# A transformer block in one kernel: products without a reader in TensorE's gaps, and a new order of the first bodies

### What does this kernel compute?

```python
mod = (_silu(L0_c) @ L0_wmod).reshape(16, 6, 1, -1)
sa, ca, ga, sb, cb, gb = (mod[:, i] for i in range(6))
ga, gb = (2 * (g >= 0) - 1) * jnp.maximum(jnp.abs(g), 0.25)        # for each of the two
h = _layernorm(x) * (1 + ca) + sa
q, k, v = h @ wq.T + bq, h @ wk.T + bk, h @ wv.T + bv              # 16 heads of 8
p = softmax(q @ k.T * scale + window_bias)                        # |i - j| <= 32
x = x + ga * ((p @ v) @ wo.T + bo)
h = _layernorm(x) * (1 + cb) + sb
scores = softmax(h @ gate_w.T)                                    # 8 experts
top, sel = top_k(scores, 2)
routed = sum over e in sel: (silu(h * top_e @ w1[e]) * (h * top_e @ w3[e])) @ w2[e]
shared = (silu(h @ w1s) * (h @ w3s)) @ w2s
x = x + gb * (routed + shared)
```

### Which lines change?

Three things are in the diff. TensorE gets 121 products: 14 of the identity with itself at the very start, and 107 (`warm`) of query weights with the weights, 384 columns each, in 25 places up to `scores(1, 14)`; they write to PSUM bank A, and nobody reads it before the first expert overwrites it. The lists of the first bodies get a new order on all engines (a part of it is shown). Some steps of the start move into these lists: the split of the expert weights, the clearing of the queries' second half, the first gates and bias rows; the GpSimd cast `ones_q(1)` moves ahead of the first layer norm.

```diff
+            def warm(count):
+                for i in range(count):
+                    mm(ps["A"][:, 0:3 * D], wqh[:, 0, :], wqh[:].rearrange("p k d -> p (k d)"), start=True, stop=True)
+
+            pe.wait_ge(cst, IDENT)
+            for i in range(14):
+                mm(ps["A"][:, 0:128], ident[:], ident[:], start=True, stop=True)
             pe.wait_ge(w_in, 112)
+            pe.wait_ge(s_wh, 1)
             pe.wait_ge(s_sl, 1)
...
+            warm(3)
             pe.wait_ge(s_md, 1)
-            pe.wait_ge(cst, IDENT)
             flip(0, l1, ln1, "M1")
             pe.wait_ge(s_wl, 1)
+            warm(4)
             project_q(0)
             project_k(0)
-            project_v(0)
 
             def fill():
 
+                warm(8)
+                project_v(0)
                 scores(0, 0)
                 scores(0, 1)
+                warm(8)
                 scores(0, 2)
+                warm(3)
                 scores(0, 3)
+                flip(1, l1, ln1, "M1")
+                warm(3)
                 scores(0, 4)
-                flip(1, l1, ln1, "M1")
+                warm(6)
                 scores(0, 5)
                 project_q(1)
+                project_k(1)
                 scores(0, 6)
-                project_k(1)
+                warm(5)
+                scores(0, 7)
+                scores(0, 8)
+                warm(3)
+                scores(0, 9)
...
+                scores(1, 13)
+                warm(7)
+                scores(1, 14)
                 values(1, 6)
                 values(1, 7)
-                scores(1, 12)
-                scores(1, 13)
-                scores(1, 14)
-                project_v(2)
+                values(1, 8)
                 router_t(0)
                 scores(1, 15)
+                expert(0, 0)
                 scores(2, 0)
-                values(1, 8)
+                scores(2, 1)
                 turn_sums(1)
-                scores(2, 1)
+                project_v(2)
...
-                expert(0, 0)
                 scores(2, 5)
```

```diff
 (SyncE, start)
-            put_q(0, 0)
-            put_ql(0, 0)
-            put_k(0, 0)
-            put_kl(0, 0)
-            sp.wait_ge(s_mw, 32)
-            load_bias(0)
-            sp.wait_ge(z_in[0], 1)
-            load_q(0, 0, 0)
-            load_k(0, 0, 0)
-            load_ga(0)
-            load_gb(0)
-            load_bias(1)
-            sp.wait_ge(z_in[1], 1)
-            load_q(0, 1, 0)
-            load_k(0, 1, 0)
...
+                put_rows()
+                put_q(0, 0)
+                put_ql(0, 0)
+                put_k(0, 0)
+                put_kl(0, 0)
+                load_q(0, 0, 0)
+                load_k(0, 0, 0)
+                load_bias(0)
+                load_ga(0)
+                load_q(0, 1, 0)
+                load_k(0, 1, 0)
+                load_gb(0)
+                load_bias(1)
```

More of the change, by code:

```diff
@@ L299, in load_bias @@
                     sp.wait_ge(xb_d, b)
+                else:
+                    sp.wait_ge(s_mw, 32)
                 sp.dma_start(brow[:], b_scr[bass.ds(b, 1)].to_broadcast([128, D])).then_inc(b_in, 16)
             def load_ga(b):
-                if not seq_is(b, 0):
+                if b > 0:
                     sp.wait_ge(wg_d, b)
+                else:
+                    sp.wait_ge(s_mw, 32)
                 sp.dma_start(arow[:], m_scr[bass.ds(b, 1), 0, :].to_broadcast([128, D])).then_inc(a_in, 16)
             def load_gb(b):
-                if not seq_is(b, 0):
+                if b > 0:
                     sp.wait_ge(f_d, b)
+                else:
+                    sp.wait_ge(s_mw, 32)
                 sp.dma_start(grow[:], m_scr[bass.ds(b, 1), 1, :].to_broadcast([128, D])).then_inc(g_in, 16)
@@ L353, in load_q @@
                     sp.wait_ge(sc_mm, NMB * b - HB if h == 0 else NMB * b)
+                else:
+                    sp.wait_ge(z_in[h], 1)
                 sp.wait_ge(q_scr_w, 48 * b + 48)
@@ L364, in load_k @@
                     sp.wait_ge(sc_mm, NMB * b - HB if h == 0 else NMB * b)
+                else:
+                    sp.wait_ge(z_in[0], 1)
                 sp.wait_ge(k_scr_w, 48 * b + 48)
@@ L412, in store, with put_rows @@
                 sp.dma_start(out[bass.ds(b, 1)].rearrange("o (a p) d -> p (o a) d", p=128), yt[:]).then_inc(out_d, 16)
+            def put_rows():
+                sp.wait_ge(s_mr, 1)
+                sp.dma_start(m_scr, mrow[:, 0:2]).then_inc(s_mw, 16)
+                sp.dma_start(b_scr, mrow[:, 2]).then_inc(s_mw, 16)
             load_x(0)
@@ L448, in fill @@
                 load_q(1, 1, 1)
+                load_ga(1)
+                load_bias(2)
                 put_sums(0)
@@ L454, in fill @@
                 load_ga(2)
+                load_bias(3)
                 put_k(2, 0)
@@ L480, in fill @@
                 get_scores(1, 2)
+                put_sums(2)
+                load_ga(3)
                 get_scores(1, 3)
-                put_sums(2)
+                get_sums(2)
                 load_q(3, 1, 1)
-                get_sums(2)
                 load_k(3, 1, 1)
-                load_ga(3)
+                put_q(4, 0)
+                put_ql(4, 0)
                 load_bias(4)
                 store(0)
-                put_q(4, 0)
-                put_ql(4, 0)
                 put_k(4, 0)
@@ L497, in fill @@
                 get_scores(2, 0)
+                get_scores(2, 1)
+                load_gb(1)
                 load_q(4, 1, 0)
@@ L510, in fill @@
                 store(1)
+                get_scores(2, 3)
                 load_gb(2)
@@ L778, in _ @@
                                  allow_small_or_imprecise_dtypes=True))
+            ones_q(1)
             spread_var(0, l1, ln1)
@@ L782, in _ @@
             normal(0, l1, ln1)
[L783 to L788, removed]
             def fill():
                 spread_var(1, l1, ln1)
+                expand_v(0, 0)
+                expand_v(0, 1)
+                add_bias(0)
                 inverse(1, l1, ln1)
+                gate_wo(0)
                 shift(1, l1, ln1)
@@ L800, in fill @@
                 normal(2, l1, ln1)
+                add_bias(2)
                 expand_v(1, 0)
-                add_bias(2)
+                expand_v(1, 1)
                 gate_wo(1)
@@ L829, in fill @@
                 normal(1, l2, ln2)
+                gate_wo(2)
                 scaled_low(0, 4, 0)
@@ L871, in fill @@
                 route_weights(2)
+                gate_wo(3)
                 scaled_low(1, 6, 1)
@@ L895, in fill @@
                 normal(3, l2, ln2)
+                gate_wo(4)
                 scaled_low(2, 4, 0)
@@ L1217, in expert, with copy_w13, copy_w2 @@
                 nc.scalar.activation(th[:, par], banks(b, n)[0], ACT.Tanh, scale=0.5).then_inc(th_d, 1)
+            def copy_w13():
+                act.wait_ge(e_in, 32)
+                nc.scalar.activation(w13h[:], w13f, ACT.Copy).then_inc(s_wh, 1)
+            def copy_w2():
+                act.wait_ge(e_in, 32)
+                nc.scalar.activation(w2s[:], w2f, ACT.Copy, scale=0.5).then_inc(s_w2, 1)
             high_h1(0)
@@ L1221, in _ @@
             high_k(0)
-            act.wait_ge(e_in, 32)
-            nc.scalar.activation(w13h[:], w13f, ACT.Copy).then_inc(s_wh, 1)
-            nc.scalar.activation(w2s[:], w2f, ACT.Copy, scale=0.5).then_inc(s_w2, 1)
             def fill():
+                copy_w13()
+                copy_w2()
                 probabilities(0, 0, 0)
@@ L1230, in fill @@
                 probabilities(0, 2, 0)
+                high_h1(1)
                 probabilities(0, 3, 0)
-                high_h1(1)
                 probabilities(0, 4, 0)
+                high_q(1)
                 probabilities(0, 5, 0)
-                high_q(1)
                 high_k(1)
@@ L1270, in fill @@
                 probabilities(1, 15, 1)
+                expert(0, 0, 0)
                 copy_sums(1)
@@ L1276, in fill @@
                 scaled_high(0, 1, 0)
+                probabilities(2, 4, 0)
                 high_h1(3)
-                probabilities(2, 4, 0)
-                expert(0, 0, 0)
                 scaled_high(0, 2, 0)
                 probabilities(2, 5, 0)
+                expert(0, 1, 1)
                 high_q(3)
-                expert(0, 1, 1)
                 scaled_high(0, 3, 0)
@@ L1296, in fill @@
                 router_exp(1)
+                expert(0, 4, 0)
                 scaled_high(0, 5, 0)
-                expert(0, 4, 0)
                 probabilities(2, 12, 0)
@@ L1337, in fill @@
                 router_exp(2)
+                scaled_high(1, 5, 1)
                 expert(1, 4, 1)
-                scaled_high(1, 5, 1)
                 probabilities(3, 12, 1)
@@ L1841, in finish, with clear_q, split_w13 @@
                                         ALU.mult).then_inc(f_d, 1)
+            def clear_q():
+                nc.vector.memset(q4[0:KROWS, 1].bitcast(F32), 0.0).then_inc(z_in[1], 1)
+            def split_w13():
```

(206 more changed lines are left out.)

42 lines of the change are left out of this document (7 added, 35 removed).

### What did one profiled run look like?

How to read it: one execution, slowest core, us unless ns; L and a number is a source line. 1 busy time by engine, 2 the same in 40 slices (tenths; PEclk the granted TensorE clock), 3 DMA queues, 4 the chain that set the end, 5 groups by cost and what they waited for, 6 DMA issues and landing times. The chain is left out here.

```text
span 705.5 us, 19126 instructions
## 1 busy us (share of the span) xinstructions
PE 648.6 (92%) x5940; PEld 552.5 (78%) x5940; DVE 597.1 (85%) x1568; ACT 555.5 (79%) x2458; POOL 564.8 (80%) x667
## 2 busy tenths in 40 slices
PE   3267887999999999999999999999999999999897
PEld 2156676888878888888888888888888888887686
DVE  6545657999989998999999989999998999898685
ACT  3267667998888897989888888989889898986352
POOL 5340344999898998999898989899998899898674
PEclk9999999999999999999999999999999999999999
DMA  5677457968698869697778678796867877743231
GB/s 173 179 144 171 133 135 190 236 172 226 131 271 205 202 160 252 156 244 197 199 194 214 202 219 202 187 225 179 214 191 201 219 190 213 168 120 98 75 127 31
DMA packets 193861, 127.78 MB, mean 181 GB/s; under 512 B 110640, under 2 KB 170720, under 8 KB 193632
## 3 DMA queue, kind: packets, MB, share of 16 engines
q1 hardware_dynamic: 193760, 126.56, 68.8%
HBM read 96.36 MB, written 30.17 MB: 179 GB/s over the span
## 5 line engine op out<-in xcount | busy, mean ns | idle before, releaser
L1174 ACT ACTIVATE p<-ps_s,nmx 128x96 f32<-128x96 f32 x1024 | 331.6, 343 | 38.4 <-DVE nmx L1719 35.3
L1174 ACT ACTIVATION_READ_ACCUMULATOR p<-ps_s,nmx 128x1 f32 x1024 | 213.9, 209 | 0.0
L2661 PEld LDWEIGHTS ps_s<-k,q 128*128 128x128 f32 x1024 | 149.8, 211 | 44.5 <-ACT p L1174 17.1
L2661 PE MATMUL ps_s<-k,q 128*128 128x96 f32 x1024 | 158.3, 293 | 27.0 <-DMA k<-k_scr 13.5
L726 POOL TENSOR_TENSOR xs<-h,sbc 128x512 f32<-128x512 f32 x128 | 165.5, 1300 | 18.1 <-DMA sbc<-s_scr 16.6
L1719 DVE TENSOR_REDUCE nmx<-ps_s 128x4 f32<-128x384 f32 x256 | 137.7, 551 | 46.0 <-PE ps_s L2661 45.6
L732 POOL TENSOR_TENSOR xl<-xs,xh 128x512 fp32r<-128x512 f32 x120 | 153.3, 1283 | 20.2 <-ACT xh L1196 20.1
L2729 PE MATMUL ps_Y<-w2s,g 128*128 128x128 f32 x1152 | 153.5, 279 | 0.4 <-DVE g L1825 0.4
L2729 PEld LDWEIGHTS ps_Y<-w2s,g 128*128 128x128 f32 x1152 | 140.5, 192 | 5.6 <-DVE g L1825 0.7
L1736 DVE STREAM_TRANSPOSE pt<-p 128x384 f32<-128x384 f32 x256 | 133.7, 553 | 1.8 <-PE ps_O L2684 1.1
L1196 ACT ACTIVATE xh<-xs 128x512 fp32r<-128x512 f32 x128 | 79.8, 635 | 35.9 <-POOL xs L726 35.5
(11 more groups left out here) (134 smaller groups left out, 959.1 us busy)
## 6 DMA issues: line engine op xcount, KB each, us to landing
sbc<-s_scr SPq DMA_DIRECT2D x64, 512.0 KB, 6.3
k<-k_scr SPq DMA_DIRECT2D x64, 384.0 KB
q<-q_scr SPq DMA_DIRECT2D x128, 96.0 KB
k<-k_scr SPq DMA_DIRECT2D x32, 336.0 KB
q_scr<-qh SPq DMA_DIRECT2D x32, 256.0 KB, 3.3
k_scr<-kh SPq DMA_DIRECT2D x32, 256.0 KB, 2.7
xr<-x SPq DMA_DIRECT2D x16, 256.0 KB, 3.2
q_scr<-ql SPq DMA_DIRECT2D x16, 256.0 KB, 4.0
```

Of the source, the lines that this page charges most:

```text
L1174: last = nc.scalar.activation(p[:, n % PRING, gg, :], ps_s[:, n % 2, MK * gg:MK * gg + MK], ACT.Exp, bias=nmx[:, n, gg:gg + 1], accum_out= ...
L2661: last = mm(ps_s[:, n % 2, MK * gg:MK * gg + MK], heads[:, h, gg, nl], k4[:, h, gg, :, MB * nl:MB * nl + MB], start=gg == 0, stop=gg == HG ...
```

### How long did it take before?

| | before |
|---|---|
| median of 3 runs | 704.89 us |
| the profiled execution's own time | 707.2 us |
| its span | 705.5 us |
| mean granted TensorE clock | 0.998 |
| TensorE busy | 648.6 us (92%) |
| VectorE (DVE) busy | 597.1 us (85%) |
| GpSimd (POOL) busy | 564.8 us (80%) |
| ScalarE (ACT) busy | 555.5 us (79%) |
| DMA, mean over the span | 181 GB/s |

### What did the forecast say?

The start was taken as bound by a PSUM-bank round trip, with TensorE at its lower rate: 8.8 us from round trips and 3 us from other products, order at nothing; 704.9 - 12 = 693 us, range 684 to 701.

### Did it help?

Run time went down by 1.2%.

The changed kernel takes 696.68 us (median of 4 runs, 694.25 to 698.54) where the kernel before takes 704.71 us (4 runs): a ratio of 0.9875, with a 95% interval of 0.9841 to 0.9908. That is 1.25% of 704.7 us, or 8.8 us (6.5 to 11.2); the two medians differ by 8.0 us.

The account below looks back on a forecast made before the run.

Parts of the forecast that it names:

- The round trip of the two PSUM banks bounds the start, and becomes 0.55 us shorter: 8.8 us over bodies 0 and 1: Score groups between 37.51 and 109.26 us: 32 groups are 16 round trips, each 0.55 us shorter at the high rate, 8.8 us.
- Added products cost nothing: TensorE's gaps in the start: products cost nothing where they end before the wait behind them; early gaps are long enough.
- The rate stays high from the first scores on: TensorE in the start: added products fill gaps and, if they bring the high rate from the first scores, shorten round trips.
- 3 us more from shorter projections and transposes on the path: Same stretch as the score groups: projections, transposes and output products get shorter by a third to a half, 3 us.
- The new order is worth nothing, plus or minus 2 us: The new order of steps itself: put at nothing, plus or minus 2 us.
- Slower if the rate doesn't rise, 720 us: Strongest rival, score groups: round trip 4.6 us in place of 3.17 over 14 trips, near 720 us; slower given 0.11.
- Only half is gained if the chain to the first expert is latency: Milder rival, attention sums through router to first expert: latency a faster TensorE leaves unchanged, only half gained; no own chance.

### Why the prediction came true, and where its sum was off

The forecast was 693 us, 12 us less than before; measured was 696.7 us, 8 to 9 us less. The main cause of the gain is the rate of TensorE. (A body is what the kernel does around one sample's attention scores, which come in 16 groups of four products; bodies 0 and 1 are the first two.) Before the change TensorE runs the first bodies with gaps and at 1.2 GHz, up to the first experts at 118.6 us: a 512-column product takes 0.63 us there and 0.39 us behind. The added products keep it busy without a break from 37.9 to 48.1 us, after which it gets 2.4 GHz. The 121 products alone, in the old order, made the kernel 1.10% faster (0.47 to 1.73%), 7.8 us, where the whole change brought 8.8 us. The cause is shown from the other side too: with the new order and no products a group of scores takes 1.09 us, as before, and body 1 takes 36.4 us and not 31.5. The Trainium skill, page "TensorE: Matmul & The Clock Gate", section "Part 1: The HAM clock gate (the "warmup" mystery)", says that the low level is the engine's default and that activity lifts it; the traces agree in that.

Point by point:

- *The round trip of the two PSUM banks bounds the start, and becomes 0.55 us shorter: 8.8 us over bodies 0 and 1.* Right in mechanism: where the rate is high, the round trip is 2.62 to 2.94 us in place of 3.17, so 0.2 to 0.55 us shorter. That the sum agrees is in part luck. Bodies 0 and 1 did take 8.8 us less in the trace (31.74 to 29.01, 37.53 to 31.46), but in them are also the shorter projections and transposes, which the prediction counted apart, and the slow first groups, which it left out; and the shares are 2.7 us in body 0 and 6.1 us in body 1, not 4.4 each. The end that the prediction gave to the stretch, 109.26 us, is the second group of sample 2; the first starts at 106.78 us.
- *Added products cost nothing.* Wrong for the first five groups. TensorE had the high rate from about 21 us on and lost it at 27.8 us, while it waited 12.67 us for the first keys; so it is low when they land, and until it rises the added products take 0.3 us each and lie on the path. The sixth group starts 11.04 us behind the first, in the new order without products 8.51 us behind: the price is 2.5 us. 72 more products in that wait kept the rate high up to the first scores and cut those 11.04 us to 8.16, but the keys landed 1.9 us later in that execution, and the kernel as a whole was no faster (0.9905 of the time before, beside 0.9875).
- *The rate stays high from the first scores on.* Half right. It was low at the first scores, rose at 48 us, fell for 3.4 us at 55 us and again in part of 92.5 to 109.6 us.
- *3 us more from shorter projections and transposes on the path.* Too large, and its share inside bodies 0 and 1 can't be told apart from the round trips: together the two terms came to 8.8 us there, not to 11.8. Ahead of the first scores the products, which speed up the projections, brought 1.4 us in the old order (37.51 to 36.15), 1.0 us in the new one, and 0.2 us in the new one with the cast later, one execution each. Behind body 1 the change brought 1.75 us up to sample 1's experts, but that stretch is as long with the products alone (49.35 us) as before (49.63 us), so this part belongs to the order.
- *The new order is worth nothing, plus or minus 2 us.* This step failed most. The lists of steps as changed, with the early cast in them and without the products, made the kernel 3.7 us faster (0.52%, 0.27 to 0.78%). On top of the products the step from 7.8 to 8.8 us is within the 2 us, but it covers two things of opposite sign. The order without products and with the cast in a later place made the kernel 6.2 us faster (0.88%, 0.59 to 1.17%). The cast ahead of the first layer norm, alone in the kernel before, made it 5.6 us slower (0.79%, 0.48 to 1.10%): it holds up a VectorE product of 16 columns for 3.44 us in place of 0.17, and all that follows waits. In the diff it is one line. GpSimd was idle at its new place; what counts is what VectorE did beside it. So the first scores, 0.4 us later than before with the whole change, are 3.6 us later by the cast, 2.2 us earlier by the order and 1.0 us earlier by the products, as far as single executions tell.
- *Slower if the rate doesn't rise, 720 us.* It did not come about: the rate rose at 48 us, behind five groups with 20 added products between them. By the terms given, 14 round trips of 4.6 us in place of 3.17 add 20 us, which gives 725 us and not 720.
- *Only half is gained if the chain to the first expert is latency.* Left open. From the first scores of sample 2 to the first expert product it took 11.9 us before and 11.5 us with the products alone, so hardly less; but the rate was low again there from 97.0 us to 107.2 us.

The net of 8.8 us is thus not a sum of independent parts. Products alone bring 7.8 us, the order without the early cast 6.2 us, the cast costs 5.6 us: 8.4 us if added. In the new order the products bring 5.1 us (0.9948 to 0.9875) with the early cast, and 6.6 us (0.9912 to 0.9819) with the later one; the intervals are too wide to say that these differ from 7.8. With the cast moved later the changed kernel was 12.8 us faster than before (1.81%, 1.25 to 2.37%).

How the order gains was not taken apart. Without the products it makes body 0 2.2 to 2.6 us shorter, at the low rate all through in the run with the early cast; and it makes the stretch from the first scores of sample 2 to sample 1's experts 2.4 to 2.7 us shorter, where it also gets the high rate earlier (with the early cast from 104 us for 6.8 us, then from 114 us on; before the change from 118.7 us on). With the products in place it makes body 0 no shorter (28.69 to 29.01 us), and that stretch only 1.1 to 1.5 us. Which step does it, and how much of it is the rate, is open.

### What carries over to other kernels?

The length of one product of known shape tells the rate of TensorE; compare it between the start and the steady part before trusting a clock column. Where a start is bound by a round trip through TensorE and two other engines, dense products without a reader in its gaps can pay for themselves; those in a stretch where the rate is still low have a price, 2.5 us here. A step moved into an engine's idle time is free only if the engines that run beside it are not held up: look at what VectorE does when a long GpSimd operation on SBUF starts.

### What did the runs show of the hardware?

- TensorE can be busy for most of a stretch and stay at the low rate. Before the change TensorE was busy 31.6 of 37.55 us in body 1 (69.25 to 106.80 us), with no wait of over 1.3 us in it, and never got the high rate.
- The rate also fell under a busy TensorE: in the changed kernel at 92.6 us, with no idle time over 0.66 us since 80 us. Among scores and added products, transposes and the router's products (eight of 8 columns in 1.06 us) stand ahead of it. What made it fall was not tested.
- GpSimd is held up in the same way by VectorE. In the changed kernel a GpSimd operation of 128x4 took 2.60 us beside a VectorE subtraction of 2.56 us with two SBUF inputs; the next one of its size took 0.20 us:

```profile
25.48 2.56 DVE L1869 TENSOR_TENSOR w13l<-sbc,w13h 128x2304 fp32r<-128x2304 f32 x1
25.50 2.60 POOL L665 TENSOR_TENSOR l_ve<-l_mv,mone 128x4 f32<-128x4 f32 x1 [6.54 <-DVE l_mv L1701]
...
28.05 0.20 POOL L666 TENSOR_TENSOR l_ve<-l_mv,meps 128x4 f32<-128x4 f32 x1
```
